# First cross attention of a Perceiver-like stack: set-up and queries moved inside its program, output projection into its tail

**Trace summary.** How to read it: one execution, slowest core, us unless ns; L and a number is a source line. 1 busy time by engine, 2 the same in 40 slices (tenths; PEclk the granted TensorE clock), 3 DMA queues, 4 the chain that set the end, 5 groups by cost and what they waited for, 6 DMA issues and landing times. The chain is left out here.

```text
span 2071.4 us, 37335 instructions
## 1 busy us (share of the span) xinstructions
PE 1838.5 (89%) x15780; PEld 1615.2 (78%) x15780; DVE 1319.8 (64%) x1605; ACT 907.7 (44%) x1340; POOL 250.2 (12%) x132
## 2 busy tenths in 40 slices
PE   4999999999856987999996998998699898889887
PEld 4888888889755766898885887887599886777775
DVE  5666667666657755878883446445569546587774
ACT  3434333433326332555452227225333434576774
POOL 0232232322210001222220000000200000000011
PEclk9999999999977997999997999999899999799998
DMA  5200000000031332554543110100145303477763
GB/s 208 93 22 22 12 22 11 22 22 2 1 127 61 132 134 89 177 173 173 178 167 127 32 31 4 41 21 2 67 165 183 120 21 124 175 292 266 282 247 129
DMA packets 38658, 216.28 MB, mean 104 GB/s; under 512 B 5344, under 2 KB 5600, under 8 KB 14832
## 3 DMA queue, kind: packets, MB, share of 16 engines
q1 hardware_dynamic: 37360, 205.76, 28.4%
q0 software_dynamic: 1152, 8.39, 1.1%
HBM read 213.61 MB, written 0.52 MB: 103 GB/s over the span
## 5 line engine op out<-in xcount | busy, mean ns | idle before, releaser
L149 DVE TENSOR_TENSOR w_lo<-raw,w_hi 128x2048 fp32r<-128x2048 f32 x132 | 301.3, 2291 | 129.5 <-ACT w_hi L141 123.0
L141 ACT CAST w_hi<-raw 128x2048 fp32r<-128x2048 f32 x130 | 246.7, 1908 | 240.1 <-PE psum L164 147.1
L162 PE MATMUL psum<-xt_hi,w_hi 128*128 128x256 f32 x976 | 285.2, 292 | 31.6 <-DVE w_lo L149 19.5
L163 PE MATMUL psum<-xt_lo,w_hi 128*128 128x256 f32 x976 | 281.1, 288 | 0.0
L164 PE MATMUL psum<-xt_hi,w_lo 128*128 128x256 f32 x976 | 280.9, 288 | 0.0
L162 PEld LDWEIGHTS psum<-xt_hi,w_hi 128*128 128x128 f32 x976 | 192.3, 197 | 38.8 <-issue 21.8
L163 PEld LDWEIGHTS psum<-xt_lo,w_hi 128*128 128x128 f32 x976 | 192.3, 197 | 0.2
L164 PEld LDWEIGHTS psum<-xt_hi,w_lo 128*128 128x128 f32 x976 | 192.0, 197 | 0.0
L1648 DVE TENSOR_REDUCE at_mx<-psum 128x2 f32<-128x512 f32 x128 | 79.6, 685 | 135.3 <-PE psum L1748 135.3
L162 PE MATMUL psum<-x_ct_hi,x_wk_hi 128*128 128x256 f32 x512 | 148.4, 290 | 4.4 <-DVE x_ct_lo L629 4.4
L163 PE MATMUL psum<-x_ct_lo,x_wk_hi 128*128 128x256 f32 x512 | 144.9, 283 | 0.0
(11 more groups left out here) (331 smaller groups left out, 4410.2 us busy)
## 6 DMA issues: line engine op xcount, KB each, us to landing
raw<-in_weights SPq DMA_DIRECT2D x174, 1024.0 KB, 4.9
x_raw<-in_ctx SPq DMA_DIRECT2D x32, 512.0 KB, 3.6
a_bv<-in_a_bv SPq DMA_DIRECT2D x1, 2048.0 KB, 7.2
x_cos<-in_cos SPq DMA_DIRECT2D x1, 1024.0 KB, 6.8
x_sin<-in_sin SPq DMA_DIRECT2D x1, 1024.0 KB, 8.8
residual<-in_x SPq DMA_DIRECT2D x1, 512.0 KB, 3.6
x_bias<-in_x_bo SPq DMA_DIRECT2D x2, 256.0 KB, 7.8
a_bias<-in_a_bo SPq DMA_DIRECT2D x2, 256.0 KB, 6.6
```

The lines of the kernel that those rows point to most:

```text
L141: act.copy(to, self.raw[:, first % RAW]).then_inc(self.hi_ready, 1)
L149: dve.tensor_tensor(to, self.raw[:, first % RAW], hi.bitcast(F32), ALU.subtract)\
L162: pe.matmul(out, lhs[0], rhs[0], start=first, stop=False)
L163: pe.matmul(out, lhs[0], rhs[1], start=False, stop=False)
```

**Starting point.**

| | us |
|---|---|
| time, median of 3 (2074.25 to 2079.34) | 2075.62 |
| profiled execution, its own time | 2073.28 |
| its span | 2071.4 |
| TensorE busy (share of the span) | 1838.5 (89%) |
| DVE busy | 1319.8 (64%) |
| ScalarE busy | 907.7 (44%) |
| first query product of TensorE starts at | 21.40 |
| first key projection starts at | 44.50 |
| first product of the output projection starts at | 580.13 |
| its last addition to the residual starts at | 593.90 |

**Reference program.**

```python
def _L0_xattn_ref(latents, context, cos, sin, ln_lat_g, ln_lat_b, ln_ctx_g, ln_ctx_b, Wq, Wkv, Wo, bo):
    lat = layer_norm(latents, ln_lat_g, ln_lat_b)
    ctx = layer_norm(context, ln_ctx_g, ln_ctx_b)
    q = (lat @ Wq)                      # 16 heads of 64
    k, v = split(ctx @ Wkv)             # 16 heads of 64
    k = apply_rope(k, cos, sin)
    attn = clip(einsum("bhnd,bhsd->bhns", q, k) * 64 ** -0.5, -11.0, 11.0)
    out = einsum("bhns,bhsd->bhnd", softmax(attn), v)
    return out @ Wo + bo

x = x + _L0_xattn_ref(_layernorm(x), ctx_1024, ...)
x = x + _L0_attn_ref(_layernorm(x), ...)
...
```

**Patch.** The block of constants and the first call of `normalize` are gone. The attention's own program now loads x, makes the identity matrix, normalises the latents twice and turns them; x and the first context chunk are loaded first, then the key tile and the value tile of the first head group, the rotation tables, the other key and value tile, and the query tiles last. The queries are made per half, between the values and the scores of units 0 and 1, in plain f32 from the raw tile. The sums of the last batch are taken per head group, the output weights are split during the last unit into the buffers of the key weights, and the output projection is made per batch inside the same block: batch 0 after the last scores, batch 1 at the end. The two first weight tiles of the next layer are split there too, and the block of the output projection is gone. The diff, cut to its core:

```diff
@@ -33,7 +33,7 @@
-X0_WQ, X0_WK, X0_WV, X0_WO = 0, 2, 4, 6
+X0_K, X0_V, X0_Q, X0_WO = (0, 2), (1, 3), (4, 5), 6
...
+        xt = o_last[:].rearrange("p (k b) t -> p k (b t)", b=B)
+        lat_a = pr[:].rearrange("p h t k q -> p (h t k q)")[:, 0:B * D].rearrange("p (b d) -> p b d", b=B)
...
+        def sums_bank(b, g):
+            return BP + 1 if (b, g) == (B - 1, 0) else BS + g
+        def out_bank(b):
+            return (BP, BS + 2)[b]
...
+                sp.dma_start(c.x[:], c.dram["x"].rearrange("b p d -> p b d")).then_inc(c.x_loaded, 16)
                 load(0)
                 sp.dma_start(col[:, 0, :], c.dram["ln_ctx_g"]).then_inc(tables, 16)
                 sp.dma_start(col[:, 1, :], c.dram["ln_ctx_b"]).then_inc(tables, 16)
+                c.load_weight(sp, X0_K[0])
+                c.load_weight(sp, X0_V[0])
+                sp.dma_start(lat[:, 0, :], c.dram["ln_lat_g"]).then_inc(lat_ready, 16)
+                sp.dma_start(lat[:, 1, :], c.dram["ln_lat_b"]).then_inc(lat_ready, 16)
                 sp.dma_start(cos[:], c.dram["cos"]).then_inc(tables, 16)
                 sp.dma_start(sin[:], c.dram["sin"]).then_inc(tables, 16)
+                c.load_weight(sp, X0_K[1])
                 load(1)
-                for t in range(X0_WV, X0_WO):
+                c.load_weight(sp, X0_V[1])
+                for t in X0_Q:
                     c.load_weight(sp, t)
                 sp.dma_start(bias[:], c.dram["x0_bo"].partition_broadcast(P)).then_inc(bias_ready, 16)
                 for n in range(2, 4):
                     load(n)
-                for t in range(X0_WK + RAW, X0_WO + RAW):
+                for t in range(X0_WO, X0_WO + RAW):
                     c.load_weight(sp, t)
                 for n in range(4, CHUNKS):
                     load(n)
+                for t in range(X0_WO + RAW, X0_WO + RAW + 2):
+                    c.load_weight(sp, t)
...
+                def lat_root_of(rnd):
+                    act.wait_ge(lat_var, rnd + 1)
+                    act.activation(lat_root[:], lat_mv[:, :, 1], ACT.Sqrt, bias=c.eps[:, 0:1]).then_inc(lat_rooted, 1)
+                def queries(half):
+                    for i in range(2):
+                        p = 4 * half + 2 * i
+                        act.wait_ge(q_ready, p + 1)
+                        act.copy(q[:, p // 2, 0, :], c.psum[:, BS + p % 4, 0:T]).then_inc(q_out, 1)
+                    act.wait_ge(q_ready, 4 * half + 4)
+                    act.sem_inc(c.hi_ready, 1)
+                act.wait_ge(c.const_ready, 1)
+                lat_root_of(0)
                 root_of(0)
-                root_of(1)
+                c.split_hi(act, X0_K[0], to=wk_hi[:, 0])
+                lat_root_of(1)
                 for half in range(2):
                     context_out(0, half)
-                c.split_hi(act, X0_WK + 1, to=wk_hi[:, 1])
-                for t in range(2):
-                    c.split_hi(act, X0_WV + t)
+                c.split_hi(act, X0_V[0], to=c.w_hi[:, 0])
+                act.wait_ge(lat_ready, 32)
+                for k in range(KC):
+                    act.wait_ge(xt_turned, 1)
+                    act.activation(xt[:, k, :], c.psum[:, BS + 2 + k // 2, T * (k % 2):T * (k % 2) + T], ACT.Identity,
+                                   scale=lat[:, 0, k:k + 1], bias=lat[:, 1, k:k + 1]).then_inc(xt_ready, 1)
+                root_of(1)
+                c.split_hi(act, X0_K[1], to=wk_hi[:, 1])
+                c.split_hi(act, X0_V[1], to=c.w_hi[:, 1])
                 for m in range(UNITS):
                     n = m // 2
                     if m >= 1:
@@ -590,13 +602,18 @@
                     if n + 1 < CHUNKS:
                         context_out(n + 1, m % 2)
                     for j in range(NT):
+                        if m == UNITS - 1:
+                            act.wait_ge(k_ready, TG * UNITS)
+                            c.split_hi(act, X0_WO + j, to=wk_hi[:, j])
                         values(m, j)
+                    if m < 2:
+                        queries(m)
                 for g in range(G):
                     high(0, g)
                 exps(UNITS - 1)
-                act.sem_inc(c.w_used, 2)
                 for t in range(2):
-                    c.split_hi(act, X0_WO + t)
+                    c.split_hi(act, A0_WQK + t, to=c.w_hi[:, c.slot(A0_WQK + t)])
+                act.sem_inc(c.w_used, 6)
                 for g in range(G):
...
+                    dve.reciprocal(inv[:].rearrange("p k q -> p (k q)"), c.psum[:, sums_bank(b, g), :]).then_inc(inv_ready, 1)
...
-                for t in range(2):
-                    c.split_lo(dve, X0_WQ + t)
+                own = c.dve_chain
+                def lat_spread(rnd, src):
+                    for b in range(B):
+                        own.done(dve.bn_stats(lat_stats[:, b, :], src[:, b, :]))
+                    own.wait()
+                    for b in range(B):
+                        own.done(dve.bn_aggr(lat_mv[:, b, :], lat_stats[:, b, :]))
+                    own.wait()
+                    dve.sem_inc(lat_var, 1)
+                def lat_norm(rnd, src, dst):
+                    dve.wait_ge(lat_rooted, rnd + 1)
+                    own.step(dve.reciprocal(lat_rstd[:], lat_root[:]))
+                    for b in range(B):
+                        dve.tensor_scalar(dst[:, b, :], src[:, b, :], lat_mv[:, b, 0:1], lat_rstd[:, b:b + 1],
+                                          ALU.subtract, ALU.mult).then_inc(lat_normed, 1)
+                    dve.wait_ge(lat_normed, B * (rnd + 1))
+                def queries(half):
+                    for i in range(2):
+                        p = 4 * half + 2 * i + 1
+                        dve.wait_ge(q_ready, p + 1)
+                        dve.tensor_copy(q[:, p // 2, 1, :], c.psum[:, BS + p % 4, 0:T]).then_inc(q_swapped_out, 1)
+                    dve.sem_inc(c.lo_ready, 1)
+                dve.memset(c.eps[:], EPS).then_inc(c.const_ready, 1)
+                dve.wait_ge(c.x_loaded, 16)
+                lat_spread(0, c.x)
                 spread(0)
-                for p in range(1, 8, 2):
-                    dve.wait_ge(q_ready, p + 1)
-                    dve.tensor_copy(q[:, p // 2, 1, :], c.psum[:, p % 4, 0:T]).then_inc(q_swapped_out, 1)
-                spread(1)
+                lat_norm(0, c.x, c.a)
                 norm(0)
-                c.split_lo(dve, X0_WK, to=wk_lo[:, 0], hi=wk_hi[:, 0])
+                lat_spread(1, c.a)
+                c.split_lo(dve, X0_K[0], to=wk_lo[:, 0], hi=wk_hi[:, 0])
+                lat_norm(1, c.a, lat_a)
                 for half in range(2):
                     context_lo(0, half)
+                c.split_lo(dve, X0_V[0], to=c.w_lo[:, 0], hi=c.w_hi[:, 0])
+                spread(1)
                 norm(1)
-                c.split_lo(dve, X0_WK + 1, to=wk_lo[:, 1], hi=wk_hi[:, 1])
-                for t in range(2):
-                    c.split_lo(dve, X0_WV + t)
-                dve.wait_ge(consts, 2)
+                dve.wait_ge(consts, 3)
                 dve.wait_ge(tables, 64)
                 for m in range(UNITS):
                     n = m // 2
@@ -690,48 +733,67 @@
                         clamp(m - 1)
                     rotate(m, 0)
                     rotate(m, 1)
+                    if m == 0:
+                        c.split_lo(dve, X0_K[1], to=wk_lo[:, 1], hi=wk_hi[:, 1])
+                        c.split_lo(dve, X0_V[1], to=c.w_lo[:, 1], hi=c.w_hi[:, 1])
                     if m >= 1:
                         add(m - 1)
                     if m == PER:
                         for g in range(G):
                             divide(0, g)
                         dve.memset(acc[:], 0.0).then_inc(consts, 1)
-                        dve.wait_ge(consts, 3)
+                        dve.wait_ge(consts, 4)
                     if n + 1 < CHUNKS:
                         context_lo(n + 1, m % 2)
+                    if m < 2:
+                        queries(m)
                     if m % 2 == 0 and n + 2 < CHUNKS:
                         spread(n + 2)
                     if m % 2 == 1 and n + 2 < CHUNKS:
                         norm(n + 2)
+                for t in range(2):
+                    c.split_lo(dve, X0_WO + t, to=wk_lo[:, t], hi=wk_hi[:, t])
                 for g in range(G):
                     low(0, g)
+                dve.wait_ge(bias_ready, 16)
                 clamp(UNITS - 1)
                 add(UNITS - 1)
-                dve.wait_ge(bias_ready, 16)
                 for b in range(B):
                     dve.tensor_tensor(c.x[:, b, :], c.x[:, b, :], bias[:], ALU.add).then_inc(x_biased, 1)
-                for t in range(2):
-                    c.split_lo(dve, X0_WO + t)
                 for g in range(G):
                     divide(1, g)
+                c.split_lo(dve, A0_WQK, to=c.w_lo[:, c.slot(A0_WQK)], hi=c.w_hi[:, c.slot(A0_WQK)])
+                dve.wait_ge(x_biased, B)
                 for g in range(G):
```

(137 more changed lines are left out.)

**Outcome.** New time over old: 0.9924, so faster.

The changed kernel takes 2060.01 us in the median (2058.72 to 2061.33, 4 runs), beside 2075.18 us for the kernel before on the same chip: a ratio of 0.9924, with a 95% interval of 0.9909 to 0.9939. The prediction was 2063.5 us. The profiled execution took 2060.22 us with a span of 2058.5 us, 12.9 us less than the 2071.4 us of before.

The account below looks back on a forecast made before the run. The prediction took TensorE to bound the first cross attention's loop, left unchanged, with gains only at its two ends. Its terms summed as 2075.6 - 3 (head) - 9 (tail) = 2063.6 us; it predicted 2063.5 us, range 2056 to 2070.5.

Parts of the forecast that it names:

- TensorE waits at both ends and not in the loop: First cross attention: TensorE bounds the loop, whose steady state stays unchanged; the change acts on the two ends, where TensorE waits.
- Tail, 9 us: End of the first cross attention: batch 0 projected while DVE clamps and adds; gain 8 us, plus 1 us at block's end.
- The divisions start when TensorE's outputs and sums end, near 570 us, and leave batch 1 to start near 577.5 us: Tail: outputs and sums end near 570 us, divisions near 574.5 us, batch 1's projection starts near 577.5 us after a split.
- A 2.3 us split still stands ahead of batch 1: Tail: a weight split of 2.3 us still stands before the last low parts, ahead of batch 1's projection.
- Batch 1 starts from a low clock: Tail: batch 1's projection starts near 577.5 us and, from a low clock, ends near 586 us.
- Head, the first keys 23.5 us earlier: Head: loads land near 16 us, transposes are done during the load, so keys start near 21 us, 23.5 us earlier.
- Head, net 3 us: Head: earlier keys less queries, latents' transposes (1.28 us) and a TensorE stall of some 5.5 us; net gain about 3 us.
- The stop itself: Head: DVE's chunk 1 normalisation waits for ScalarE's root, taken only after the turned latents; TensorE stalls some 5.5 us.
- Queries in plain f32 cost 14 us: Head: 32 matmuls of 256 columns cost about 14 us, priced from 16 of 128 columns in 3.54 us.
- Strongest way to the other side: Head: tables and key tile land near 25 us, low-clock values and queries; loses some 12 us, kernel 2079 us; slower 0.03.
- The size: Whole kernel: head 3 us and tail 9 us off 2075.6 us sum to 2063.6 us; predicted 2063.5 us, faster 0.83.

Follow-up runs that it names:

- the changed tail alone: The kernel before, keeping its head (blocks for constants and normalisation, weight order, queries), with only the diff's tail hunks: 2063.51 us, ratio 0.9939.
- the changed head alone: The kernel before with set-up and queries inside the attention's program and keys first; sums, output weight splits and projection as before: 2072.11 us, ratio 0.9983.

**Why the prediction was right, and where its terms were off.**

The main cause of the measured outcome is the tail. With the changed tail alone the kernel took 2063.5 us, against 2074.9 us of the kernel before in the same session; with the changed head alone it took 2072.1 us. And in the tail the largest term is that half of the output projection, 24 of 48 products, now runs while DVE works on the other batch: with that half put back to the very end, and nothing else, the stretch from the last scores to the next normalisation grew from 29.36 to 35.11 us (before the change it was 39.11 us) and the kernel took 2067.6 us. The forecast of the tail holds in size; the forecast of the head, 3 us, was two to three times what the traces show.

- *TensorE waits at both ends and not in the loop.* Right. In the changed kernel it is busy for 458.05 of the 460 us from 90 to 550 us. Between the scores of units 1 and 31 the two kernels differ by 0.85 us of 480, less than that stretch varies between profiles (479.6 to 481.4).
- *Tail, 9 us (8 us up to the last addition to the residual, 1 us at the block's end).* Measured in the trace: 9.75 us. It splits into three. The products behind the last low parts took 13.77 us for both batches (580.13 to 593.90) and 7.95 us for one (575.05 to 583.00): 5.82 us. In the other profiles the same work took 12.89 and 13.11 us for both batches and 7.33 to 8.22 us for one, so this term is good to about 1 us. Their start came 2.98 us earlier relative to the last scores: 3.86 us because the 4.49 us of output weight splits no longer stand ahead of the divisions, 1.32 us because there is no block end and TensorE starts after the first low part, less 2.20 us for the next layer's split, put on that chain. And the block's end took 1.37 in place of 2.32 us, 0.95 us. Only the first of the three, and the 2.3 us split, were tested by a run of their own; the others are read from the two traces.
- *The divisions start when TensorE's outputs and sums end, near 570 us, and leave batch 1 to start near 577.5 us.* The place was close (20.0 us after the last scores, where 20.4 were forecast), but the wait was another, so this was partly luck. DVE's two divisions ran back to back from 563.93 to 572.2 us, and the first began 3.15 us before TensorE's last sums ended. With batch 0's products moved behind the sums, the sums ended 3.1 us earlier after the last scores and the divisions started no sooner (8.9 us after them in both kernels). The chain of the tail is DVE's: clamp, add, bias, two divisions, a weight split, low parts.
- *A 2.3 us split still stands ahead of batch 1.* Right: with it moved behind the low parts the stretch shrank by 1.98 us, although the whole kernel's time (2060.3 us against 2060.0 us) cannot show it.
- *Batch 1 starts from a low clock.* Right: after 7.96 us of waiting the granted clock averaged 0.54 from 575 to 580 us, nearly all of it at the level of 1.2 GHz, and was 1.00 (2.4 GHz) from 580 to 583 us. With batch 0's products moved into the wait, TensorE idled 5.3 us only and still started at 0.50. The page "TensorE: Matmul & The Clock Gate" of the Trainium skill (Part 1) describes these two levels, the low one after idling; the trace agrees.
- *Head, the first keys 23.5 us earlier.* Right: 23.11 us earlier. The rotation tables had landed by 16.3 us, where near 16 us was forecast from the rate of the loads, and the keys started 5.1 us later.
- *Head, net 3 us.* Too much by the traces. The scores of unit 1 start 1.25 us earlier; in the six profiles with this head (one of them with the root taken earlier) they start between 73.81 and 76.43 us, in the two with the head of before at 76.19 and 76.52 us, about 1 us apart on average. By the medians the changed head alone brought 2.8 us, which its profiled execution does not show. Of 23.11 us, 14.29 us were gone by the scores of unit 0: queries of one half 7.07 us and 0.61 us for their copy, 3.67 us more of waiting for DVE (4.95 against 1.28 us), transposes of the latents 1.04 us, and 1.63 us more for the value products, which began at the low clock (36.58 to 43.86 us, with a granted clock of 0.58 up to 41 us, against 54.70 to 60.35 us). The remaining 0.27 us is that the transposes of the context chunk took 1.11 us in place of 0.66 us, at the low clock too, while the keys took 0.16 us less. Unit 1, with the other queries, took 7.57 us more. The term that was missing is the low clock behind TensorE's stop, 2.1 us. The stop itself, ahead of those transposes, was 4.8 us, where 5.5 were forecast, and had the cause that was forecast: with ScalarE's root of the second context chunk taken earlier, it was gone.
- *Queries in plain f32 cost 14 us.* 2 x 7.07 us, right in size, but by luck: the row that it was priced from, 16 output products in 3.54 us, did not carry it. Those 3.54 us fell into a stretch whose granted clock was 0.50 at first; in the changed kernel the same work takes 1.97 us. That row's products also fill only 64 columns of the array each and run side by side in pairs. The two errors cancelled. At the high clock one plain f32 product of 256 columns takes 442 ns (7.07 us over 16), three passes over split parts 357 ns (119 ns apart in the timeline). So the plain form costs an estimated 2.7 us more over 32 products, and saves ScalarE and DVE the splits of two weight tiles; no run made the queries in three passes at this place. The page "FP8 and Floating Point Precision" of the Trainium skill (TensorE Precision Notes) says that true FP32 takes four passes through the array; 442 ns is 3.7 times the 119 ns of one pass, near that.
- *Strongest way to the other side: the tables land late, near 25 us, TensorE then works at a low clock, and the kernel takes 2079 us.* The mechanism is there, small: first keys started between 21.4 and 23.6 us in the profiles with this head, following the landing of the second table (16.3 to 18.5 us), and the stop was followed by the low clock, 1.63 us on the value products. It did not reach the 12 us of that case.
- *The size.* The terms gave 12 us, the two spans differ by 12.9 us, and the medians by 15.2 us. Of the 12.9 us, the head's 1.25 and the tail's 9.75 us make 11.0; 1.9 us fell where TensorE's work is the same in both kernels and such stretches vary as much by themselves, so that the forecast came this close is in part luck. The gap up to 15.2 us is put down to scatter between executions: those of before ranged from 2074.25 to 2079.34 us, while the profiled one took 2073.28 us.

**What to carry to other kernels.**

Where an engine waits for a long chain of another one (here TensorE for DVE's two divisions), it pays to cut the work that follows the wait, so that the part whose inputs are ready runs inside it. Where in the wait hardly matters (a tail of 29.4 against 29.2 us); put behind the wait, the same 24 products cost 5.75 us. What is left then is the other engine's chain: taking a 2.3 us weight split out of it shortened the tail by 2 us. Moving loads so that the main product starts sooner brings only what the moved work does not take back: list it all (the queries, 15 of 23 us here), and look in each in-order queue for a small operation that now stands behind a long wait, as ScalarE's root did behind its wait for the turned latents, 4.8 us of TensorE's time. Price an operation from rows at the clock and in the form in which it will run.

**What the runs showed of the hardware.**

Timeline of GpSimd, first in the changed kernel, then in the one with the root taken first; the first rotation of keys, the same instruction on the same shapes:

```profile
36.52 6.07 POOL L522 TENSOR_TENSOR x_kr<-x_kc,x_ks 128x512 f32<-128x512 f32 x1 [33.14 <-DVE x_ks L657]
42.55 1.29 POOL L523 TENSOR_TENSOR x_kr<-x_kc,x_ks 128x512 f32<-128x512 f32 x1
```

```profile
32.89 1.29 POOL L522 TENSOR_TENSOR x_kr<-x_kc,x_ks 128x512 f32<-128x512 f32 x1 [29.51 <-DVE x_ks L657]
```

It took 6.07 us where DVE ran two weight splits and a low part (36.35 to 41.44 us), instructions with both inputs in SBUF, and 1.29 us where DVE stood idle (from 32.8 to 36.2 us). Spans of GpSimd are rough in the profile, but this difference is far larger than the instruction itself. It cost nothing here, as the scores came at 51.53 us. The page "GPSIMD Engine Reference" of the Trainium skill (1. Specifications) says that GpSimd shares its SBUF interfaces with VectorE and contends with DVE instructions that have two SBUF inputs; these rows agree.
